# A six-stage layer kernel on one core: zone front in another order, attention tail with an earlier normalise and identity products, output in five transfers

## The chip, the cores and the metric

One core of one Trainium2 chip runs the whole program; the other cores are not used. The metric is the device time of one execution, in microseconds (us). Names: TensorE is PE (its weight loads PEld), VectorE is DVE, ScalarE is ACT, GpSimd is POOL, SyncE is SP. L12 is line 12 of the kernel before.

## What is computed

Six residual blocks run over x, 16 batches of 256 tokens, 128 channels, float32:

```python
x = x + 0.5 * _L0_ffn_ref(_layernorm(x), ...)    # 8 experts, top 2, plus a shared one
x = x + _L0_attn_ref(_layernorm(x), ...)         # 16 heads of 8, 4 key heads
x = x + 0.5 * _L0_ffn_ref(_layernorm(x), ...)
x = x + 0.5 * _L1_ffn_ref(_layernorm(x), ...)    # 8 zones, top 3 for each batch
x = x + _L1_attn_ref(_layernorm(x), ...)         # latent attention, 8 heads
x = x + 0.5 * _L1_ffn_ref(_layernorm(x), ...)
```

The zone block, which the change touches at both ends:

```python
pooled = x.mean(axis=1)
h = jnp.tanh(pooled @ W1 + b1)
probs = jax.nn.softmax(h @ W2 + b2, axis=-1)
top_p, top_i = jax.lax.top_k(probs, TOP_K)
top_w = top_p / top_p.sum(axis=-1, keepdims=True)
for e in range(N_ZONES):
    z = jax.nn.gelu(x @ Wa[e]) @ Wb[e]
    zone_outputs = zone_outputs + z * w[:, e, None, None]
return x + zone_outputs
```

## The kernel before, in words

The stages are `f0, a0, f0, f1, a1, f1` (experts, attention, experts, zones, attention, zones). x stays in SBUF as `X`, 32 tiles of 128 tokens; an expert stage works in 8 chunks of 4 tiles, attention and zone stages in 16 batches of 2 tiles. There is no scheduler: each engine has its queue written out by hand, with a function for each stage and engine (`f1_pe`, `a1_dve`, ...), and semaphores between them. An instruction stands where its function calls it, and a wait holds up everything behind it on that engine. Functions of one stage also issue work of the next; `FRONT`, `TAIL` and `ZTAIL` hand such steps over.

Precision: a product in float32 is made of three products of rounded halves, high x high, high x low, low x high. So each zone's weights (`zone_up`, `zone_down`, 1024 columns) are split into a high half, rounded by ScalarE (`split_high`, L1952), and a low half, weight minus high (`split_low`, L1976, on VectorE). Zones 6 and 7 are split in two pieces of 512 columns, the low ones on GpSimd (`low_part`, L1969). `HIGHS` is the order of the high halves; `POOL_LO` and `DVE_LO` say which engine makes which low halves, and give the counts that others wait for. `DVE_LO` is

```python
POOL_LO = (6, 7)
DVE_LO = (0, 1, 2, 3, 4, 5)
```

The zone front is the passage from the second expert stage to the first zone stage (`n == PREP_IN`):

- TensorE: the last products of the experts, products that prepare the attention's head matrices (`prep_pe_heads`, `prep_pe_out`, L1807 is their last), the turning of the last normalised chunk (`next_turn(7)`, L928), then the zones. For z = 0 to 47 (batch z // 3, k-th pick z % 3): `up(z)`, 12 matmuls (L2125), and two steps later `down(z - 2)`, 12 matmuls (L2142). `up(2)` waits for both lower halves of the hidden values of z = 0, `up(3)` for those of z = 1.
- VectorE: lower halves of zones 0 and 1, `back(7)` (residual add L699, statistics L702 and L707 of the last chunk, which waits for TensorE's turned sums), lower halves 2 and 3, `next_bias(7)` (L713, waits for GpSimd's power step), lower halves 4 and 5, `next_low(7)` (L719, L720: low part and sum of the turned chunk), `residual` (L2271, L2275), `prep_dve` (L1846, L1847), then `low(z, 0)`, `low(z, 1)` (L2293) for each z.
- ScalarE: high halves, `prep_act_heads` (L1820), `next_normed(7)` (L805), `next_copy(7)` (L814, the turned chunk's high part), `prep_act` (L1827 to L1833: head matrices, key bias, output matrix), then a table load, and for each z `gelu(z)` (L2220) and `high(z, 0)`, `high(z, 1)` (L2230).
- GpSimd: `low_part(7, 1)`, `next_power(7)` (L261, L263: variance to 1/sqrt), then waits for all high and low halves, and for each z copies the picked zone's weights to `SL` (`select`: L2394 up, L2396 down). `up(z)` waits for its copy.

The second attention (`a1`) goes batch by batch in `step(i)`, each of eight slots `m`; its tail is i = 15. Slots hold scores (L1448), `values` (L1463, sums L1472), `turn` (L1483), `back` (L1489: the normalised outputs turned), `project_out` (L1496). VectorE's `normalise(b, g)` (L1690, L1691) divides by the sums; `add` (L1698) is the residual, `x_new`. In the last step the router of the last zone stage runs between them for the first ten batches: `route_logits`, `route_softmax` (L2016 to L2018), three picks (L2024 to L2034), weights, diagonal (L2048), and TensorE's spread product (L1987) ahead of `project_out(14)`. GpSimd's `pair` (L1377) adds two blocks of exponentials. The last zone stage then starts with what is left: `turn(15, 0)`, `values(15, 1)`, `up(0)`, `turn(15, 1)`, `up(1)`, `back(15)`, `project_out(15)`.

`keep_busy(pe, o, count)` (L167) issues `count` matmuls of the identity with itself into a PSUM bank whose content isn't used. It stands at the start of both attentions (L1089, L1517) and of the expert stages (L667, L671), not in this tail.

Output: four transfers of 512 KB on SyncE's queue (L2443), each after four batches of the last stage.

## Time and profile before

| what | value |
|---|---|
| device time, median of 3 | 1439.98 us (1439.55, 1439.98, 1446.33) |
| the profiled execution's own time | 1449.88 us |
| its span, first to last instruction | 1448.1 us |
| TensorE, VectorE, ScalarE, GpSimd busy | 1393.1, 1124.1, 977.7, 637.9 us |
| mean granted TensorE clock | 0.988 |
| chain that ended last | PE 82%, DVE 9%, ACT 3%, issue 3% |
| second expert stage to zones | around 870 to 895 us of the span |
| second attention's tail | around 1260 to 1297 us |
| last output transfer issued | 1444.49 us |

How to read it: the profile is one execution, recorded instruction by instruction. Busy shares are averages; what a place is worth is read from what ended the wait there. In brackets behind a row stands how long the engine was idle before it and which instruction ended that. The granted clock is 1.00 at 2.4 GHz and 0.50 at 1.2 GHz; a value between is a stretch with both. A plain float32 matmul is recorded as two passes, and rows of the same line that follow each other are merged (x16).

### The profile page before, as it was taken

To read this page: it belongs to the slowest core of one execution; us is meant where nothing else is said; L and a number is where in the kernel's file an instruction comes from. 1 tells how busy PE (TensorE), PEld (TensorE's weight loads), DVE (VectorE), ACT (ScalarE), POOL (GpSimd) and SP (SyncE) were. 2 spreads that over 40 slices of the span, in tenths; PEclk is the share of its full clock that TensorE was granted. 3 is DMA by queue.
4 is the path that set the end of the run, shared out by engine and by line. 5 is a ranking of instruction groups with operands and counts; after the bars stand their busy time and mean duration, and the time that the engine had idled before them with its cause. 6 is when DMAs were issued, how large, how long until landed. Compare 5 with 4: busy or idle time off the path is not lost.

```text
span 1448.1 us, 26900 instructions
## 1 busy us (share of the span) xinstructions
PE 1393.1 (96%) x9296; PEld 1115.4 (77%) x9296; DVE 1124.1 (78%) x2500; ACT 977.7 (68%) x1765; POOL 637.9 (44%) x601
## 2 busy tenths in 40 slices
PE   6999999999999999999999998999989999989998
PEld 5788888766666665778888877999967777769998
DVE  7777776698888898578777786787788889856765
ACT  6666666557777776765666667877656666658886
POOL 6566666600000000146666665677512323356664
PEclk9999999999999999899999999999999999989999
DMA  6000000000000000002000001000000000000001
GB/s 184 1 2 1 1 1 1 1 1 1 1 1 1 1 1 2 1 1 90 1 16 1 15 2 58 2 2 1 1 1 1 2 2 1 2 1 2 16 16 30
DMA packets 13317, 16.82 MB, mean 12 GB/s; under 512 B 768, under 2 KB 10496, under 8 KB 12928
## 3 DMA queue, kind: packets, MB, share of 16 engines
q1 hardware_dynamic: 13184, 15.11, 3.4%
q8 instruction: 75, 1.23, 0.4%
q14 instruction: 58, 0.48, 0.1%
HBM read 13.01 MB, written 2.10 MB: 10 GB/s over the span
## 4 chain that ended last, share of the span: by engine, by line
PE 82%; DVE 9%; ACT 3%; issue 3%; POOL 1%; DMA 1%; SPq 0%; DVEq 0%; POOLq 0%; ACTq 0%
PE PS L865 19%; PE PS L892 9%; PE PS L2125 9%; PE PS L2142 8%; PE PS L1034 5%; PE PS L1054 5%; PE PS L1042 4%; PE PS L1013 2%; PE PS L1438 2%; PE PS L1463 2%; PE PS L1472 2%; PE PS L1448 1%; PE PS L1496 1%; PE PS L1420 1%; DVE AR L1242 1%
## 5 line engine op out<-in xcount | busy, mean ns | idle before, releaser
L764 POOL TENSOR_TENSOR RR<-AR,RR 128x512 fp32r<-128x512 f32 x150 | 194.1, 1294 | 136.2 <-ACT RR L793 130.7
L836 ACT ACTIVATE AR<-PS 128x512 f32<-128x512 f32 x224 | 133.9, 598 | 146.4 <-PE PS L865 143.5
L728 DVE TENSOR_TENSOR AR<-AR,PS 128x512 f32<-128x512 f32 x224 | 153.4, 685 | 101.5 <-PE PS L865 90.1
L1159 ACT ACTIVATE AR<-PS 128x512 f32<-128x512 f32 x256 | 152.3, 604 | 85.7 <-PE PS L1042 85.0
L1242 DVE TENSOR_REDUCE AR<-PS 128x2 f32<-128x512 f32 x256 | 172.3, 686 | 21.5 <-PE PS L1034 20.7
L865 PE MATMUL PS<-XHI,WG 128*128 128x512 f32 x448 | 179.4, 400 | 0.2
L865 PE MATMUL PS<-XHI,WU 128*128 128x512 f32 x448 | 175.5, 392 | 2.0 <-DVE AR L728 2.0
L734 DVE TENSOR_TENSOR AR<-AR,PS 128x512 f32<-128x512 f32 x224 | 154.0, 687 | 11.0 <-PE PS L881 2.9
L2125 PE MATMUL PS<-XHI,SL 128*128 128x256 f32 x576 | 135.1, 290 | 4.4 <-DVE XTR L2293 2.5
L2396 POOL CAST SL<-ZW 128x1024 fp32r x96 | 100.3, 1044 | 86.4 <-PE PS L2142 85.7
L2220 ACT ACTIVATE PS<-PS 128x1024 f32<-128x1024 f32 x96 | 96.8, 1009 | 58.6 <-PE PS L2125 58.3
L2125 PE MATMUL PS<-XLO,SL 128*128 128x256 f32 x576 | 133.9, 288 | 1.7 <-DVE XTR L2293 1.3
L372 POOL TENSOR_SCALAR LN<-LN 128x28 f32<-128x28 f32 (+1 forms) x2 | 0.4, 210 | 305.1 <-DVE LN L360 305.1
L1034 PE MATMUL PS<-XLO,XHI 128*128 128x512 f32 x256 | 129.5, 506 | 2.9 <-DVE AR L1242 2.4
L892 PE MATMUL PS<-RR,WD 128*128 128x512 f32 x450 | 127.1, 391 | 2.0 <-POOL RR L764 2.0
L2293 DVE SCALAR_TENSOR_TENSOR XTR<-PS,AR,RR 128x512 fp32r<-128x512 f32 x128 | 90.1, 745 | 46.2 <-ACT RR L2230 46.1
L2142 PE MATMUL PS<-XTR,SL 128*128 128x256 f32 x640 | 124.0, 283 | 0.3 <-DVE XTR L2293 0.3
L764 POOL TENSOR_TENSOR H<-AR,H 128x512 fp32r<-128x512 f32 x74 | 95.7, 1293 | 54.3 <-ACT H L793 52.5
L1584 ACT ACTIVATE AR<-PS 128x512 f32<-128x512 f32 x128 | 76.7, 603 | 46.8 <-PE PS L1448 46.1
L2394 POOL CAST SL<-ZW 128x1024 fp32r x96 | 100.3, 1044 | 16.7 <-DVE IDX L2055 6.8
L2142 PE MATMUL PS<-RR,SL 128*128 128x256 f32 x512 | 103.2, 284 | 2.3 <-DVE AR L2010 2.3
L793 ACT ACTIVATE RR<-AR 128x512 fp32r<-128x512 f32 x150 | 93.8, 625 | 16.5 <-DVE AR L734 11.8
(303 smaller groups left out, 3581.6 us busy)
## 6 DMA issues: line engine op xcount, KB each, us to landing
X<-in_x SPq DMA_DIRECT2D x4, 512.0 KB, 6.5
out_x<-X SPq DMA_DIRECT2D x4, 512.0 KB, 3.2
AR<-in_w SPq DMA_DIRECT2D x1, 1792.0 KB, 11.7
AR<-in_zone_down SPq DMA_DIRECT2D x7, 256.0 KB, 4.8
XT<-in_w SPq DMA_DIRECT2D x1, 1608.0 KB, 6.6
AR<-in_zone_up SPq DMA_DIRECT2D x6, 256.0 KB, 5.4
XT<-in_sel SPq DMA_DIRECT2D x1, 896.0 KB, 6.7
SM<-in_small SPq DMA_DIRECT2D x1, 857.5 KB, 7.0
```

The costliest lines, as they stand in the source:

```text
L728: v.tensor_tensor(PRD[:, m % 2, :], SIL[:, m % 2, :], bank(2 + m % 2), ALU.mult).then_inc(S.prod, 1)
L734: v.tensor_tensor(GAT[:, m % 2, :], PRD[:, m % 2, :], bank(4 + m // SHARED), ALU.mult).then_inc(S.gated, 1)
L764: g.tensor_tensor(HL[k % 3], GAT[:, m % 2, :], HH[k % 3].bitcast(F32), ALU.subtract).then_inc(S.h_lo, 1)
L836: act.activation(SIL[:, m % 2, :], bank(m % 2), ACT.Silu).then_inc(S.silu, 1)
L865: last = pe.matmul(out, w[i][:, m * P:(m + 1) * P], x[:, bass.ds(c * 512, 512)], start=(j == 0), stop=(j == 2))
L892: last = pe.matmul(bank(6), WD[i][:, m, :], h[k % 3], start=(m == 0 and j == 0), stop=(m == MT0 - 1 and j == 2))
L1034: pe.matmul(bank(m % 2), QS0[b % 3][:, j * SEQ + k * P:j * SEQ + (k + 1) * P], KS0[b % 3][:, 2 * gp:2 * gp + 2, :], start=True, stop=True) ...
L1159: act.activation(PT[:, g % 2, k, 2 * jp:2 * jp + 2, :], bank(2 + m % 2).rearrange("p (j q) -> p j q", j=2), ACT.Exp, scale=SC0).then_inc(S ...
L1242: v.tensor_reduce(MX[:, 2 * m:2 * m + 2], bank(m % 2).rearrange("p (h k) -> p h k", h=2), AX.X, ALU.max)\
L2125: last = pe.matmul(o, SL[:, k, 0, i, m * P:(m + 1) * P], x[:, b * SEQ:(b + 1) * SEQ], start=(j == 0), stop=(j == 2))
L2142: last = pe.matmul(bank(4 + b % 2)[:, 0:SEQ], SL[:, k, 1, i, m * P:(m + 1) * P], h[z % 3][:, at], start=(k == 0 and m == 0 and j == 0), st ...
L2394: g.tensor_copy(SL[:, k:k + 1, 0, :, :], ZW[:, bass.ds(e, 1), 0, :, :].bitcast(F32)).then_inc(S.sel_u, 1)
```

## The change

- Zone front: GpSimd makes one more low half, zone 0's, behind its last piece of zone 7; VectorE makes one half ahead of `back(7)` and four behind it, and only then `next_bias(7)`. `next_low(7)` and `residual` move behind the lower halves of z = 0, `prep_dve` ahead of them. On TensorE `next_turn(7)` moves behind `up(0)`. On ScalarE the four head copies move ahead of `next_normed(7)`, and `next_copy(7)` behind `high(0, 1)`.
- Attention tail: in the last step `normalise(14, 1)` stands in slot 3 instead of 4, ahead of the softmax. Three groups of four identity products are added: before and behind `values(15, 0)`, and before `values(15, 1)`.
- Output: five transfers, of 6, 4, 3, 2 and 1 batches.

```diff
--- before.py
+++ after.py
@@ -183,8 +183,8 @@
         N = sems("next", "chain ln var rstd nb xn tr xt")
 
         HIGHS = (6, 7, 0, 1, 2, 3, 4, 5)
-        POOL_LO = (6, 7)
-        DVE_LO = (0, 1, 2, 3, 4, 5)
+        POOL_LO = (6, 7, 0)
+        DVE_LO = (1, 2, 3, 4, 5)
         LOADS = (0, 1, 2, 6, 7, 3, 4, 5)
 
         SEMS = {kind: sems(kind, which) for kind, which in kinds.items() if kind in stages}
@@ -747,8 +747,7 @@
             links[(stages[n], "gate_chain")] = ch.n
             if to_zones(n):
                 next_low(NC - 2)
-                for e in DVE_LO[0:2]:
-                    split_low(v, n + 1, e, ST[n + 1].z_lo2)
+                split_low(v, n + 1, DVE_LO[0], ST[n + 1].z_lo2)
             back(NC - 1)
             FRONT["dve"] = names(dict(next_bias=next_bias, next_low=next_low))
 
@@ -779,6 +778,7 @@
                 chunk(c)
             if to_zones(n):
                 low_part(n + 1, 7, 1)
+                split_low(g, n + 1, 0, ST[n + 1].z_lo)
             if ahead(n):
                 next_power(g, n, NC - 1, TPC)
 
@@ -1537,8 +1537,12 @@
                         next_turn(i - 2)
                     if m == 3 and done:
                         turn(i - 1, 1)
+                    if m == 5 and i == NB - 1:
+                        keep_busy(pe, bank(1), 4)
                     if m == 5 and now:
                         values(i, 0)
+                    if m == 5 and i == NB - 1:
+                        keep_busy(pe, bank(1), 4)
                     if m == 5 and done:
                         back(i - 1)
                     if m == 6 and now:
@@ -1738,7 +1742,7 @@
                         normed(i - 2)
                     if m == 4 and next_:
                         maxima(i + 1)
-                    if m == 4 and done:
+                    if m == (3 if i == NB - 1 else 4) and done:
                         normalise(i - 1, 1)
                     if m == 3 and far:
                         head_keys(i + 2, 0)
@@ -1817,17 +1821,17 @@
             act = nc.scalar
             act.wait_ge(S.prep_pe, 1)
             act.wait_ge(ST[n - 1].z_lo2, DVE_LO.index(2) + 1)
-            act.activation(BSA[0:64, :], bank(4, 2)[0:64, :], ACT.Copy)
-
-        def prep_act(n):
-            S = ST[n]
-            act = nc.scalar
+            heads = bank(4, 2)
+            act.activation(BSA[0:64, :], heads[0:64, :], ACT.Copy)
             act.wait_ge(S.blank, 1)
-            heads = bank(4, 2)
             act.activation(BSB[64:65, :], heads[64:65, :], ACT.Copy)
             act.activation(BSB[0:64, :], heads[0:64, :], ACT.Copy).then_inc(S.prep_hi, 1)
             act.activation(B1K2[0:64, :], T.b1k[0:64, :], ACT.Copy)
             act.activation(B1K2[64:P, :], T.b1k[0:64, :], ACT.Copy).then_inc(S.prep_copy, 1)
+
+        def prep_act(n):
+            S = ST[n]
+            act = nc.scalar
             act.wait_ge(S.prep_pe, 2)
             act.activation(cg, bank(6)[:, 0:2 * H], ACT.Copy).then_inc(S.prep_copy, 1)
             act.activation(cb[0:1, :], bank(6)[0:1, 2 * H:3 * H], ACT.Copy).then_inc(S.prep_copy, 1)
@@ -2105,7 +2109,6 @@
                 if n == PREP_IN:
                     prep_pe_heads(n + 1, 1)
                     prep_pe_out(n + 1)
-                FRONT["pe"].next_turn(NC - 1)
             xh, xl = halves(n)
             three = ((0, xh), (0, xl), (1, xh))
 
@@ -2164,6 +2167,7 @@
             if resident:
                 A = TAIL["pe"]
                 A.turn(NB - 1, 0)
+                keep_busy(pe, bank(1), 4)
                 A.values(NB - 1, 1)
                 up(0)
                 A.turn(NB - 1, 1)
@@ -2172,6 +2176,8 @@
                 A.project_out(NB - 1)
             for z in range(2 if resident else 0, NZ):
                 up(z)
+                if not resident and z == 0:
+                    FRONT["pe"].next_turn(NC - 1)
                 if n == PREP_IN and z == 1:
                     prep_pe_bias(n + 1)
                     pe.wait_ge(ST[n + 1].prep_lo, 1)
@@ -2211,7 +2217,6 @@
                     prep_act_heads(n + 1)
                 for t in range(TPC):
                     FRONT["act"].next_normed(NC - 1, t)
-                FRONT["act"].next_copy(NC - 1)
                 if n == PREP_IN:
                     prep_act(n + 1)
 
@@ -2242,6 +2247,8 @@
                 gelu(z)
                 high(z, 0)
                 high(z, 1)
+                if not resident and z == 0:
+                    FRONT["act"].next_copy(NC - 1)
                 if n == PREP_IN and z == 0:
                     prep_act_bias(n + 1)
                 if z % TOP1 == 1 and z > TOP1:
@@ -2276,13 +2283,9 @@
                 route_end(ch)
 
             if not resident:
-                for e in DVE_LO[2:4]:
+                for e in DVE_LO[1:]:
                     split_low(v, n, e, S.z_lo2)
                 FRONT["dve"].next_bias(NC - 1)
-                for e in DVE_LO[4:]:
-                    split_low(v, n, e, S.z_lo2)
-                FRONT["dve"].next_low(NC - 1)
-                residual()
                 if n == PREP_IN:
                     prep_dve(n + 1)
 
@@ -2337,6 +2340,9 @@
                     stats(z // TOP1 - 2)
                 if early(n) and z % TOP1 == 1 and z >= 3 * TOP1:
                     next_copy(z // TOP1 - 3)
+                if not resident and z == 0:
+                    FRONT["dve"].next_low(NC - 1)
+                    residual()
                 if resident and z == 0:
                     A.normed(NB - 2)
                     A.add(NB - 1)
@@ -2438,10 +2444,12 @@
                     f1_sp(n)
             L = ST[-1]
             ov = out.rearrange("b (t p) h -> p (b t) h", p=P)
-            for q in range(4):
-                sp.wait_ge(L.x_new, counts(len(stages) - 1).x_new + runs[stages[-1]] // 4 * (q + 1))
-                sp.dma_start(ov[:, q * 8:(q + 1) * 8, :], X[:, q * 8:(q + 1) * 8, :]).then_inc(G.out_done, 16)
-            sp.wait_ge(G.out_done, 64)
+            ends = (0, 6, 10, 13, 15, 16)
+            for first, end in zip(ends, ends[1:]):
+                ts = slice(first * TPB, end * TPB)
+                sp.wait_ge(L.x_new, counts(len(stages) - 1).x_new + end)
+                sp.dma_start(ov[:, ts, :], X[:, ts, :]).then_inc(G.out_done, 16)
+            sp.wait_ge(G.out_done, 16 * (len(ends) - 1))
 
         @block.gpsimd
         def _(g):
```

VectorE's queue in the zone front, before (L1976 low halves, L719 and L720 chunk 7 in `next_low`, L2271 and L2275 residual, L1846 and L1847 head matrices):

```order
1155 L1976 TENSOR_TENSOR ZW<-AR,ZW 128x2x512 x2
1156 L699 TENSOR_TENSOR X<-X,PS 128x512
1157 L702 BN_STATS STAT<-X 128x6 x4
1158 L707 BN_AGGR LN<-STAT 128x2 x4
1159 L1976 TENSOR_TENSOR ZW<-AR,ZW 128x2x512 x2
1160 L713 SCALAR_TENSOR_TENSOR LN<-LN 128x4
1161 L1976 TENSOR_TENSOR ZW<-AR,ZW 128x2x512 x2
1162 L719 TENSOR_TENSOR XLO<-PS,XHI 128x512
1163 L720 TENSOR_REDUCE SM<-PS 128x2
1164 L2271 TENSOR_SCALAR LN<-LN 128x32
1165 L2275 TENSOR_SCALAR LN<-LN 128x32
1166 L1846 TENSOR_TENSOR BSA<-PS,BSA 64x1024
```

And of the changed kernel (L1980 is the low half, L1850 and L1851 the head matrices, L2296 the lower halves of the hidden values, L2278 and L2282 residual):

```order
1155 L1980 TENSOR_TENSOR ZW<-AR,ZW 128x2x512
1156 L699 TENSOR_TENSOR X<-X,PS 128x512
1157 L702 BN_STATS STAT<-X 128x6 x4
1158 L707 BN_AGGR LN<-STAT 128x2 x4
1159 L1980 TENSOR_TENSOR ZW<-AR,ZW 128x2x512 x4
1160 L713 SCALAR_TENSOR_TENSOR LN<-LN 128x4
1161 L1850 TENSOR_TENSOR BSA<-PS,BSA 64x1024
1162 L1851 TENSOR_TENSOR BSB<-PS,BSB 1x1024
1163 L2296 SCALAR_TENSOR_TENSOR XTR<-PS,AR,RR 128x512 x2
1164 L719 TENSOR_TENSOR XLO<-PS,XHI 128x512
1165 L720 TENSOR_REDUCE SM<-PS 128x2
1166 L2278 TENSOR_SCALAR LN<-LN 128x32
```

One low half is gone, the other four run without the bias step between them, and the turned chunk comes after the first lower halves of hidden values.

ScalarE's queue at the same place, before:

```order
906 L1952 ACTIVATE ZW<-AR 128x2x512 x4
907 L1820 ACTIVATE BSA<-PS 64x1024
908 L805 ACTIVATE XN<-X,LN 128x128 x4
909 L814 ACTIVATE XHI<-PS 128x512
910 L1827 ACTIVATE BSB<-PS 1x1024
911 L1828 ACTIVATE BSB<-PS 64x1024
912 L1829 ACTIVATE SM<-SM 64x1
913 L1830 ACTIVATE SM<-SM 64x1
914 L1832 ACTIVATE SM<-PS 128x256
915 L1833 ACTIVATE SM<-PS 1x128
916 L2220 ACT_TABLE_LOAD
917 L2220 ACTIVATE PS<-PS 128x1024
```

And of the changed kernel (L1827 to L1830 are the same copies, L2225 the gelu, L2235 the high halves):

```order
907 L1825 ACTIVATE BSA<-PS 64x1024
908 L1827 ACTIVATE BSB<-PS 1x1024
909 L1828 ACTIVATE BSB<-PS 64x1024
910 L1829 ACTIVATE SM<-SM 64x1
911 L1830 ACTIVATE SM<-SM 64x1
912 L805 ACTIVATE XN<-X,LN 128x128 x4
913 L1836 ACTIVATE SM<-PS 128x256
914 L1837 ACTIVATE SM<-PS 1x128
915 L2225 ACT_TABLE_LOAD
916 L2225 ACTIVATE PS<-PS 128x1024
917 L2235 ACTIVATE RR<-PS,AR 128x512 x2
918 L814 ACTIVATE XHI<-PS 128x512
```

The four head copies left the stretch between the normalised chunk (L805) and the table load, and so did the copy of the turned chunk (L814).

TensorE's queue in the attention's tail, from the last scores ahead of `values(15, 0)`, before:

```order
4067 L1448 MATMUL PS<-XLO,XTR 128x256 x4
4068 L1463 MATMUL PS<-AR,SM 32x256 x8
4069 L1489 MATMUL PS<-SM,AR 128x128 x4
4070 L1448 MATMUL PS<-XLO,XTR 128x256 x2
4071 L1472 MATMUL PS<-RRF,SM 32x256 x4
4072 L1448 MATMUL PS<-XLO,XTR 128x256 x2
4073 L1987 MATMUL PS<-AR,SM 128x96
4074 L1496 MATMUL PS<-SM,XN 128x128 x4
4075 L1483 MATMUL PS<-SM,AR 128x128 x4
4076 L1463 MATMUL PS<-AR,SM 32x256 x8
```

And of the changed kernel (L170 identity products, L1991 the spread product; the other lines are the same):

```order
4068 L1448 MATMUL PS<-XLO,XTR 128x256 x4
4069 L170 MATMUL PS<-SM 128x128 x4
4070 L1463 MATMUL PS<-AR,SM 32x256 x8
4071 L170 MATMUL PS<-SM 128x128 x4
4072 L1489 MATMUL PS<-SM,AR 128x128 x4
4073 L1448 MATMUL PS<-XLO,XTR 128x256 x2
4074 L1472 MATMUL PS<-RRF,SM 32x256 x4
4075 L1448 MATMUL PS<-XLO,XTR 128x256 x2
4076 L1991 MATMUL PS<-AR,SM 128x96
4077 L1496 MATMUL PS<-SM,XN 128x128 x4
4078 L1483 MATMUL PS<-SM,AR 128x128 x4
4079 L170 MATMUL PS<-SM 128x128 x4
```

Three groups of identity products stand around `values(15, 0)` (L1463, the first) and ahead of `values(15, 1)`; nothing else moved.

## Rows read from the trace of the kernel before

**Rows 1.** The page, busy time by engine.
```profile
PE 1393.1 (96%) x9296; PEld 1115.4 (77%) x9296; DVE 1124.1 (78%) x2500; ACT 977.7 (68%) x1765; POOL 637.9 (44%) x601
```

**Rows 2.** Windows; after the length busy us per engine, then granted clock.
```profile
881.30:882.97 1.67, 0.00 (x0) 0.03 (x1) 1.00 (x2) 1.61 (x2) 1.18 (x2) 1.00 0.00 0
886.96:889.17 2.21, 0.01 (x1) 0.00 (x0) 1.60 (x3) 2.18 (x5) 1.28 (x4) 1.00 0.00 0
889.17:893.00 3.83, 3.50 (x17) 3.54 (x18) 1.59 (x3) 2.37 (x4) 0.79 (x1) 0.56 0.02 4
...
1278.89:1292.60 13.71, 11.86 (x69) 8.03 (x70) 5.07 (x26) 3.58 (x6) 2.70 (x3) 0.51 0.00 0
```

**Rows 3.** Timeline of the zone front: start us, us, engine, line, what [idle before].
```profile
875.08 2.33 DVE L1976 TENSOR_TENSOR ZW<-AR,ZW 128x1024 fp32r<-128x1024 f32 x2
878.41 2.35 DVE L1976 TENSOR_TENSOR ZW<-AR,ZW 128x1024 fp32r<-128x1024 f32 x2
880.34 0.37 PE L1807 MATMUL PS<-SM 1*1 1x128 f32 x2
881.79 1.04 POOL L2394 CAST SL<-ZW 128x1024 fp32r x1 [3.49 <-issue]
882.97 0.35 PE L2125 MATMUL PS<-XHI,SL 128*128 128x256 f32 x1 [1.67 <-POOL SL L2394]
882.99 1.02 ACT L1828 ACTIVATE BSB<-PS 64x1024 fp32r<-64x1024 f32 x1
886.18 1.01 ACT L2220 ACTIVATE PS<-PS 128x1024 f32<-128x1024 f32 x1
887.94 1.41 DVE L2293 SCALAR_TENSOR_TENSOR XTR<-PS,AR,RR 128x512 fp32r<-128x512 f32 x2 [0.61 <-ACT RR L2230]
889.50 0.41 PE L2125 MATMUL PS<-XHI,SL 128*128 128x256 f32 x1 [2.53 <-DVE XTR L2293]
893.95 0.28 PE L2125 MATMUL PS<-XHI,SL 128*128 128x256 f32 x1
```

**Rows 4.** Timeline of the second attention's tail.
```profile
1269.40 1.16 PE L1496 MATMUL PS<-SM,XN 128*128 128x128 f32 x8
1275.76 1.98 DVE L2018 TENSOR_SCALAR AR<-AR 10x8 f32<-10x8 f32 x1
1276.68 1.07 PE L1463 MATMUL PS<-AR,SM 128*32 128x256 f32 x16 [0.84 <-ACT XF L1599]
1279.56 1.11 PE L1489 MATMUL PS<-SM,AR 128*128 128x128 f32 x4 [1.81 <-DVE AR L1691]
1282.14 0.32 DVE L2048 TENSOR_TENSOR AR<-SM,AR 10x48 f32<-10x48 f32 x2
1283.44 2.08 PE L1496 MATMUL PS<-SM,XN 128*128 128x128 f32 x8
1287.55 1.93 PE L1463 MATMUL PS<-AR,SM 128*32 128x256 f32 x16 [1.18 <-DVE X L1698]
1293.41 1.01 ACT L2220 ACTIVATE PS<-PS 128x1024 f32<-128x1024 f32 x1 [0.27 <-PE PS L2125]
```

**Rows 5.** One line's instructions: duration ns min/median/max.
```profile
L1976 DVE TENSOR_TENSOR ZW<-AR,ZW x6: 1190/1218/1965, 870.1 to 879.5; 128x1024 fp32r<-128x1024 f32 x6
...
L1969 POOL TENSOR_TENSOR ZW<-AR,ZW x1: 1290/1290/1290, 869.7 to 869.7; 128x512 fp32r<-128x512 f32 x1
...
L263 POOL TENSOR_TENSOR LN<-LN,SM x48: 715/728/1864, 86.9 to 1302.5; 128x2 f32<-128x2 f32 x32, 128x4 f32<-128x4 f32 x16
```

**Rows 6.** Chain of waits, twelve matmuls of one zone at full clock.
```profile
1430.05 1.44 PE PS L2125 x12
```

**Rows 7.** Timeline ahead of the second attention, two identity products.
```profile
1050.14 0.60 PE L170 MATMUL PS<-SM 128*128 128x128 f32 x4
```

**Rows 8.** The last output transfer: timeline of its issue, and windows of its packets.
```profile
1444.49 0.37 SPq L2443 DMA_DIRECT2D out_x<-X  x1
...
1445.40:1447.30 1.90, 0.00 (x0) 0.00 (x0) 0.00 (x0) 0.00 (x0) 0.00 (x0) 0.66 0.92 275
```

## The prediction

> **What bounds the kernel now.** I read the page's busy times first: TensorE works for 96% of the span [rows 1], so time is only to be had where it stands still, or where it runs at 1.2 GHz instead of 2.4. The granted clock, stretch by stretch, shows two such places among those that the change touches [rows 2]: in the zone front it falls at 889.17 us, after 2.21 us without a matmul, and stays at half for 3.83 us; in the second attention's tail it falls at 1278.89 us, after two idle pieces of 0.84 and 1.14 us with a short burst between them, and stays at half for 13.71 us. An idle 1.67 us at 881.30 us, with full work on both sides, left it at 2.4 GHz. The timelines say what TensorE waits for.
>
> In the front [rows 3] it stands until GpSimd's first selection copy (881.79 us), which waits for the last lower half on VectorE (L1976, until 880.76). Then `up(0)`, `up(1)`; then 2.53 us until the first lower half of the hidden values (DVE L2293), which waits for ScalarE's gelu. ScalarE is late: between the turned chunk and the gelu lie the copies of the head products (L1828 and its neighbours) and a table load. In the tail [rows 4] it waits 1.81 us for `normalise` (L1691), which stands on VectorE behind the router's softmax and first pick. One softmax step takes 1.98 us, though it has 8 columns: GpSimd's pair sum holds it up.
>
> **Part 1, zone front.** GpSimd takes lower half 0. VectorE's six cost 1.19 us each when free, the first 1.97 [rows 5]. The two ahead of `back(7)` ran in 3.1 us and were done when TensorE's turned chunk came, so taking one away there frees nothing on the path. Behind `back(7)` four halves now run in one piece from 875.1 us: 4 x 1.2 = 879.9 us, or 880.8 if GpSimd's power step (0.73 us free, 1.86 here) goes in between. Before it was 880.76. So `up(0)` starts between 882.1 and 883.0; I take 883.0, since in the old order that step did run between two halves.
>
> The gain is behind it. The chunk's turning comes after `up(0)`, and the head copies (L1827 to L1830, 2.4 us, L1828 alone 1.02) move ahead of the normalising, where ScalarE waited for VectorE. ScalarE is then done with its table load by 884.4 and the gelu starts with the end of `up(0)`, at 884.65 instead of 886.18. Gelu 1.01, the first high half 0.64, both low halves 1.41: done at 887.8, where `up(2)` starts, 1.7 us before 889.50. VectorE next does the chunk's low part and sum (1.37) and the two residual steps (some 0.7 to 1.6 beside GpSimd's copies), and only then low(1): 887.8 + 2.9 + 1.4 = 892.1 us for `up(3)`, which began at 893.83 (its second matmul is the 893.95 row). **Front: -1.7 us** on the profiled execution. Had the clock not fallen there, `up(2)` and `down(0)` at 1.44 us each [rows 6] would have put the old `up(3)` at 889.5 + 2.9 = 892.4: the order alone is worth 0.3. TensorE's idle ahead of `up(0)` grows from 1.67 to some 2.3 us (880.7 to 883.0), for the turning no longer breaks it, so a short dip may come there instead; it would put the gelu at 886.0 but still leave `up(3)` near 892.2, since VectorE is the later of the two.
>
> Ends: -2.6 (selection at 879.9) and +1.0 (below).
>
> The rows show one thing against this part. The first lower half (870.08 to about 872.0) took 1.97 us while GpSimd's own half (L1969) ran to 870.97, and 1.19 with GpSimd quiet [rows 5]: the two do not run side by side. The new half on GpSimd has 1024 columns, two of L1969's 512, so 2.6 us. The Trainium skill (SBUF — State Buffer, Who interferes with whom) says that a VectorE instruction with two inputs in SBUF and a GpSimd one that reads SBUF exclude each other for a whole instruction, and that issue order decides who blocks; by it the move shares out no work at all. The trace agrees, with 1.97 against 1.19 us. I take it that VectorE, whose half 1 is ready at 870.8, goes first.
>
> **Part 2, second attention's tail.** `normalise(14)` can run at about 1275.4, as soon as its turned sums are there, and is done by 1276.1. Four identity products are eight passes (each is recorded as two), 0.11 us apart at full clock, 0.6 us for four passes [rows 7], so 1.04 for a group. Group one fills 1275.84 to 1276.9 and delays `values` by 0.2; `values` 1.07 to 1277.9; group two to 1278.8; `back(14)` then, against 1279.56. Scores and pair sums follow to 1281.5. The route product still waits for VectorE's L2048: its chain loses the 0.65 us of the `normalise` taken out of it, and ends at 1281.8 instead of 1282.46. Then `project_out` (1.16 at full clock, as the 1269.40 row; 2.08 at half) to 1283.4, turning 0.6 to 1284.0. From there to x_new is 1.15 us (1286.36 to 1287.51 before); the third group (1.04) fits into it and costs nothing. `values(15)` start at 1285.15 instead of 1287.55, end in 2.1 instead of 3.6 us at 1287.3; `up(0)` 1.44; the gelu waits for the table load and starts at 1289.2 instead of 1293.41. **Tail: -4.2 us** [rows 2, 4] if the clock holds and fell before. Where it had not fallen before, only VectorE's 0.65 is left. Ends: -4.2 and +2.4 (last rival).
>
> **Part 3, output.** The last transfer had 512 KB; its packets take 1.9 us of the 3.6 from its issue at 1444.49 us to the end [rows 8]. Now it has one batch, 128 KB: a quarter, 0.5 us. The fourth, two batches, starts with the fourteenth add at 1441.6 and is past its packets (1.0 us at that rate) before the last one is issued. **-1.4 us**; ends 0 and -1.9. The other transfers lie beside compute.
>
> **Sum.** -1.7 - 4.2 - 1.4 = -7.3 us against the profiled 1449.88 (span 1448.1, 1.8 around it). That execution is 9.9 us above the median of the three runs, 1439.98, and a dip of the clock is the kind of loss that need not be there each time. Of its two dips here I keep the long one in the median and leave out the short one: -0.3 - 4.2 - 1.4 = -5.9, **1434.1 us**. 0.5% is 7.2 us, about what a measurement of this kernel can tell from no change.
>
> **Rivals.**
> A. Both dips are in the runs of before, and neither in those of after: -7.3, 1432.7 us; with the selection at 879.9 and the shorter transfer at its best 1431.3. For it: both are in the one trace that there is. Against: those 9.9 us.
> B. Before's median has neither: -0.3 - 0.65 - 1.4, 1437.6 us. For it: the 9.9 us, and the third run (1446.33), which lies 6.4 above the other two.
> C. GpSimd's new half goes ahead of VectorE's half 1: VectorE is free at 873.6 instead of 872.2, half 1 ends at 874.8, `back(7)` ends 1.6 later, the selection too, and `up(3)` is at about 893.4: forecast + 1.3, 1435.4 us. By the Trainium skill's rule (SBUF — State Buffer, Who interferes with whom) whichever of the two issues first has the whole instruction.
> D. Slower: the identity products don't hold the clock, and stand in TensorE's queue at half rate. Place: from 1277.9 us. At half, eight passes take 2.08 us (the 1283.44 row has as many). Group two ends at 1280.0, `back(14)` (1.11) at 1281.1, scores, sums, scores and route at their rows' half-rate times at 1284.9, `project_out` at 1287.0 instead of 1285.5, and group three passes the 1.15 us of slack by 0.9: +2.4 in the tail, and with -0.3 and -1.4 that is +0.7, 1440.7 us; where before's runs had no dip, 3.5 more, 1444.2. It decides from a granted clock of 1.2 GHz ahead of 1279 us. Against it: the added work fills just the idle pieces that came before the fall.
> That the change does not do what it says can be excluded for the order of the queues, which is shown above; that the clock obeys it cannot.
>
> **Chances.** Forecast 0.37, A 0.26, B 0.20, C 0.10, D 0.05, none of these 0.02. The range, 1431.0 to 1438.0 us, takes in A with its ends, the forecast, C and B, and leaves out D and tails of A and B. Faster by over 0.5% (below 1432.8): A and the forecast's early side, 0.33; slower by over 0.5%: 0.02; within 0.5%: 0.65.
>
> **What would show it.** Front: gelu(0) some 1.5 us ahead of where it was, counted from the selection copy; `up(2)` without a 2.5 us wait. Tail: granted clock 1.0 from 1275 to 1293 us, `back(14)` straight behind the second group, gelu(0) 4 us earlier. End: some 2.2 us from the last issue to the end. Wrong: a clock at half in the tail, a lower half of 3 us on VectorE, or a stretch outside the three places that changes by over 1 us.

## The result

The changed kernel takes 1438.67 us, the median of 20 runs (1434.22 to 1445.50), the kernel before 1441.91 in 20 runs (1438.64 to 1446.33). The ratio is 0.997, with a 95% interval of 0.9958 to 0.9982: 4.3 us less, between 2.6 and 6.1 (the two medians by themselves differ by 3.2). The three runs of before that the prediction started from, which are among the 20, had 1439.98 as their median, 1.9 below that of all; the ratio on 1439.98 is 1435.7 us, and that is what the forecast of 1434.1 is to be held against. The gain is inside 0.5%, the case that had 0.65.

The profiled execution of after took 1436.37 us (span 1434.5), against 1449.88 for that of before. Of these 13.5 us of span the three places of the change hold 8.85: front 2.88 (3.2 at gelu(9), of which 0.3 is lost again later in the stage), tail 4.62 (4.4 at gelu(0)), output 1.35. The other 4.7 come from two stretches that the change does not touch, where before's clock fell and after's fell for a shorter time or not at all: 1.3 at 36 us (3.4 us at half against none), and 3.4 near 601 us (13.7 us at half against 6.8).

### The profile page after: what moved, and what is told of

Read it like the earlier page. It is cut to its first block, busy times and chain, and to the rows that moved or that the text cites. A ratio compares the mean times of both kernels' runs of the same rounds, so it can differ in the third digit from the quotient of the medians.

```text
span 1434.5 us, 26949 instructions
## 1 busy us (share of the span) xinstructions
PE 1385.4 (97%) x9320; PEld 1111.8 (78%) x9320; DVE 1121.5 (78%) x2499; ACT 976.2 (68%) x1765; POOL 640.4 (45%) x602
## 4 chain that ended last, share of the span: by engine, by line
PE 83%; DVE 9%; issue 3%; ACT 3%; POOL 1%; DMA 1%; SPq 0%; POOLq 0%; DVEq 0%; ACTq 0%
PE PS L865 19%; PE PS L892 10%; PE PS L2128 9%; PE PS L2145 8%; PE PS L1034 5%; PE PS L1054 5%; PE PS L1042 4%; PE PS L1013 2%; PE PS L1438 2%; PE PS L1463 2%; PE PS L1472 2%; PE PS L1448 1%; PE PS L1420 1%; PE PS L1496 1%; DVE AR L1242 1%
## 5 line engine op out<-in xcount | busy, mean ns | idle before, releaser
L1242 DVE TENSOR_REDUCE AR<-PS 128x2 f32<-128x512 f32 x256 | 172.2, 685 | 21.5 <-PE PS L1034 20.7
L2128 PE MATMUL PS<-XHI,SL 128*128 128x256 f32 x576 | 134.0, 288 | 3.3 <-DVE XTR L2296 2.2
L2225 ACT ACTIVATE PS<-PS 128x1024 f32<-128x1024 f32 x96 | 96.9, 1009 | 58.3 <-PE PS L2128 58.0
L2128 PE MATMUL PS<-XLO,SL 128*128 128x256 f32 x576 | 132.9, 286 | 1.5 <-DVE XTR L2296 1.3
L2296 DVE SCALAR_TENSOR_TENSOR XTR<-PS,AR,RR 128x512 fp32r<-128x512 f32 x128 | 90.1, 745 | 48.4 <-ACT RR L2235 48.3
L2400 POOL CAST SL<-ZW 128x1024 fp32r x96 | 99.7, 1038 | 11.2 <-DVE IDX L2059 5.7
L1670 DVE TENSOR_REDUCE AR<-PS 128x2 f32<-128x512 f32 x128 | 87.3, 685 | 21.9 <-PE PS L1438 21.8
```

What stands on the lines that cost most here:

```text
L1242: v.tensor_reduce(MX[:, 2 * m:2 * m + 2], bank(m % 2).rearrange("p (h k) -> p h k", h=2), AX.X, ALU.max)\
L2128: last = pe.matmul(o, SL[:, k, 0, i, m * P:(m + 1) * P], x[:, b * SEQ:(b + 1) * SEQ], start=(j == 0), stop=(j == 2))
```

## The profile after

Line numbers are those of the changed kernel: L1980 low half, L2400 selection copy, L2128 `up`, L2225 gelu, L2296 lower halves of the hidden values, L2022 softmax step, L1991 spread product, L2451 output. First the page, busy time by engine; it answers to [rows 1].

```profile
PE 1385.4 (97%) x9320; PEld 1111.8 (78%) x9320; DVE 1121.5 (78%) x2499; ACT 976.2 (68%) x1765; POOL 640.4 (45%) x602
```

24 more matmul records (three groups of eight), and still 7.7 us less busy time: work at half clock counts for more, as `project_out(14)` does with 2.08 us before [rows 4] and 1.16 in the tail's rows below.

The timeline of the zone front, as in [rows 3]. The add that begins `back(7)` (L699), which neither kernel moves, is the zero of the comparison: 873.15 us before, 868.47 here.

```profile
866.08 1.28 DVE L1980 TENSOR_TENSOR ZW<-AR,ZW 128x1024 fp32r<-128x1024 f32 x1 [0.60 <-ACT ZW L1956]
866.22 3.37 POOL L1980 TENSOR_TENSOR ZW<-AR,ZW 128x1024 fp32r<-128x1024 f32 x1
868.47 0.69 DVE L699 TENSOR_TENSOR X<-X,PS 128x512 f32<-128x512 f32 x1 [1.11 <-PE PS L902]
870.39 4.60 DVE L1980 TENSOR_TENSOR ZW<-AR,ZW 128x1024 fp32r<-128x1024 f32 x4
871.75 1.86 POOL L263 TENSOR_TENSOR LN<-LN,SM 128x4 f32<-128x4 f32 x1
876.01 1.04 POOL L2400 CAST SL<-ZW 128x1024 fp32r x1 [2.40 <-issue]
877.20 0.36 PE L2128 MATMUL PS<-XHI,SL 128*128 128x256 f32 x1 [1.06 <-POOL SL L2400]
878.90 1.01 ACT L2225 ACTIVATE PS<-PS 128x1024 f32<-128x1024 f32 x1 [0.43 <-PE PS L2128]
882.22 0.36 PE L2128 MATMUL PS<-XHI,SL 128*128 128x256 f32 x1 [1.03 <-DVE XTR L2296]
886.02 0.36 PE L2128 MATMUL PS<-XHI,SL 128*128 128x256 f32 x1 [0.69 <-DVE XTR L2296]
```

`up(0)` comes 8.73 us after the add (9.82 before), gelu(0) 10.43 (13.03), `up(2)` 13.75 (16.35). The four halves run through in 4.60 us while GpSimd's power step (L263) takes its 1.86 beside them. The 2.53 us wait ahead of `up(2)` is 1.03, and `up(3)` has a new one of 0.69. The half on GpSimd took 3.37 us: VectorE's had started 0.14 us earlier and took 1.28, and GpSimd's needed 0.8 us more than two pieces of 512 columns at 1.29 [rows 5]. That agrees with the rule of the Trainium skill (SBUF — State Buffer, Who interferes with whom) that the prediction cited: issue order decides who waits.

The tail's timeline, as in [rows 4]; the exponential of (14, 0), the zero here, is at 1250.31 us (1257.92 before), so 7.61 is to be added for before's axis.

```profile
1268.07 1.05 PE L170 MATMUL PS<-SM 128*128 128x128 f32 x8
1270.07 1.16 PE L170 MATMUL PS<-SM 128*128 128x128 f32 x8
1271.07 0.60 PE L1489 MATMUL PS<-SM,AR 128*128 128x128 f32 x4
1274.36 0.46 PE L1991 MATMUL PS<-AR,SM 10*128 10x96 f32 x2 [1.46 <-DVE AR L2052]
1274.74 1.16 PE L1496 MATMUL PS<-SM,XN 128*128 128x128 f32 x8
1276.18 1.06 PE L170 MATMUL PS<-SM 128*128 128x128 f32 x8
1277.52 1.07 PE L1463 MATMUL PS<-AR,SM 128*32 128x256 f32 x16 [0.28 <-DVE X L1702]
1281.42 1.01 ACT L2225 ACTIVATE PS<-PS 128x1024 f32<-128x1024 f32 x1
```

On before's axis `back(14)` (L1489) starts at 1278.7 (forecast 1278.8), `values(15)` at 1285.1 (1285.15), gelu(0) at 1289.0 (1289.2). All is at full rate, and the third group ends ahead of `values(15)`, which waits for the residual anyway.

Windows around the tail and around the end of the first attention; after the length busy us per engine, then granted clock.

```profile
1268.10:1285.00 16.90, 14.38 (x142) 11.62 (x141) 9.85 (x38) 8.81 (x15) 7.42 (x8) 1.00 0.00 1
600.60:607.40 6.80, 6.80 (x35) 6.80 (x34) 5.43 (x24) 4.73 (x14) 1.21 (x2) 0.50 0.00 0
```

The last output transfer is issued at 1432.32 us, and the span ends at 1434.5: 2.2 us, as forecast.

```profile
1432.32 0.37 SPq L2451 DMA_DIRECT2D out_x<-X  x1
```

## The experiments

Medians are of 8 to 12 runs (5 for the last) beside runs of before on the same chip. "Fall" is a stretch at half clock, in us. The trace columns are in us from the add L699 (front) and from the exponential of (14, 0) (tail).

| kernel | up(0) | gelu(0) | up(2) | up(4) | fall in the front | gelu(8) of the last stage | fall in the tail | mean clock |
|---|---|---|---|---|---|---|---|---|
| before | 9.82 | 13.03 | 16.35 | 23.68 | 3.4 at 889.7 | 60.06 | 13.7 | 0.988 |
| after | 8.73 | 10.43 | 13.75 | 20.50 | none | 55.47 | none | 0.997 |
| e5 (old front, old tail) | 9.83 | 12.62 | 15.94 | 23.20 | 3.4 at 884.3 | 56.03 | none | 0.999 |
| e7 (old front, identities) | 9.83 | 12.61 | 15.93 | 21.76 | none | 57.74 | 6.8 | 0.995 |
| e8 (bias between) | 9.83 | 11.53 | 14.85 | 21.60 | 3.4 at 872.9 | 55.45 | none | 0.998 |
| e12 (head copies behind) | 8.73 | 12.52 | 15.84 | 23.98 | 6.8 at 887.9 | 56.80 | 3.4 | 0.991 |
| e6 (no half on GpSimd) | 8.74 | 10.44 | 13.76 | 20.51 | none | 55.48 | none | 1.000 |
| e9 (identities near 600) | 8.73 | 11.30 | 14.62 | 20.78 | 3.4 at 877.3 | 56.79 | 3.4 | 0.996 |
| e13 (chunk later) | 8.74 | 11.17 | 14.56 | 20.71 | 3.4 at 877.4 | 55.45 | none | 0.999 |
| e14 (both) | 8.73 | 10.43 | 13.83 | 19.66 | none | 56.76 | 3.4 | 0.999 |

### One part alone: front, normalise, identities, output

`e1_front` is the changed kernel with the tail and the output as before. The other three are the kernel before with one piece of the change each: the earlier `normalise` (e3), the three identity groups (e4), the five transfers (e5).

> The kernel before with the zone front's new order alone (GpSimd half, head copies, chunk 7 behind up(0)). Theory (order): up(3) comes some 2.9 us earlier against the profile of before, of which 1.2 to 1.7 is the short dip that before's trace has; without a dip in either the gain is 1.2 to 2.0 us, span shift read at the first gelu of z = 6. Rival (dip): the gain is the dip alone, so runs of equal clock differ by under 0.5 us. Time: ratio 0.998 to 0.9995 by the first.

> The kernel before with normalise(14, 1) one slot earlier and no identity products. Theory (VectorE's chain is the wait): back(14) starts 1.5 to 1.8 us earlier and the first gelu of the last stage 0.65 us earlier where the clock is the same in both; the dip in the tail may still come. Rival (the clock is all): nothing below 0.3 us unless the dip disappears, then 3.5 to 4.2 us. Time: ratio 0.999 to 1.0 by the first, 0.997 by the second.

> The kernel before with the twelve identity products alone. Theory (the identities hold the clock, the dip is in few of before's runs): no dip in the tail, no run of it with half clock near 1279 us; the first gelu of the last stage at most 0.5 us later than in a run of before without a dip; ratio 0.999 to 1.0005. Rival (before's runs mostly have the long dip): ratio about 0.9975, 3.5 us faster. Second rival (identities stand in the way): 1 to 2 us slower, ratio 1.001.

> The kernel before with the output in five transfers alone. Theory: the last transfer's packets take 0.5 us instead of 1.9, so the end comes 1.4 us after its issue earlier than before: 2.2 us from the last issue to the end instead of 3.6; ratio 0.999. Rival (a fixed cost rules, or the fourth transfer is still under way): 3.0 us or more from issue to end, ratio 1.0.

Measured: e1 1441.46 us, ratio 0.9991 (0.9977 to 1.0005); e3 1444.53, 1.0009 (0.9990 to 1.0028); e4 1440.85, 0.9992 (0.9978 to 1.0006); e5 1440.96, 0.9988 (0.9972 to 1.0004). Every interval holds 1: single parts of 1 to 3 us are too small for whole times that move by several us with the clock. The traces tell more. e1 repeats after's front to 0.01 us up to `up(4)`. In e3 `back(14)` starts 1.88 us earlier against the exponential of (14, 0) than in e5 (19.76 against 21.64), a little more than the 1.5 to 1.8 that were expected. e5 has 2.26 us from its last residual add to the end, where the old output has 3.61: the transfers give 1.36 (3.59 against 2.23 from the last issue to the end). e4 and e5 both have gelu(8) at 56.03, without a fall: the identities cost nothing. After's 55.47 leaves 0.56 for `normalise`. e3 has it too, but a fall of 10.2 us put gelu(8) at 59.43. All three kernels here with the old front have the 3.4 us fall in it that before has; e1 has not, but it has one of 3.4 us at 956 us, later in the zone stage.

### The old front with identity products: order or clock?

```diff
                     pe.wait_ge(ST[n + 1].prep_lo, 1)
+                    keep_busy(pe, bank(5), 8)
```

> The kernel before with eight identity products on TensorE behind up(1) in the zone front, in the 2.5 us in which it waits for the first lower half of the hidden values. Theory one (the old front loses some 0.9 us to the half clock that comes after that wait and the rest of 2.9 us to its order): no stretch at half clock from 884 to 893 us; from the add of back(7) to gelu(9) 39.0 to 39.3 us (39.55 to 40.13 in the four traces of the old front, 36.97 in the new one); whole time 0.5 to 1.0 us under the kernel before. Theory two (the clock is most of the front's gain): gelu(9) at 37.0 to 37.5, whole time 2 to 2.5 us under. Theory three (identity products don't hold the clock here): a half-clock stretch of 3.4 us as before, gelu(9) at 39.6 or more.

Measured: 1440.81 us, ratio 0.9992 (0.9974 to 1.0009). The trace of e7 around the front, TensorE's rows and a window:

```profile
881.29 0.48 PE L1813 MATMUL PS<-SM 1*128 1x128 f32 x2
881.71 2.05 PE L170 MATMUL PS<-SM 128*128 128x128 f32 x16
...
884.00:893.00 9.00, 9.00 (x76) 9.00 (x77) 4.23 (x6) 7.42 (x11) 4.90 (x6) 1.00 0.00 0
```

The clock stays at 2.4 GHz. gelu(9) comes at 38.22 us: less than theory one's 39.0, more than theory two's 37.5. So the fall was worth 1.44 us (e5 against e7, both with the old order), more than the 0.9 of theory one, and 1.26 up to gelu(9) is the order (e7 against after, 38.22 to 36.96).

### The bias step between the low halves

```diff
-                for e in DVE_LO[1:]:
+                for e in DVE_LO[1:3]:
                     split_low(v, n, e, S.z_lo2)
                 FRONT["dve"].next_bias(NC - 1)
+                for e in DVE_LO[3:]:
+                    split_low(v, n, e, S.z_lo2)
```

> The changed kernel with next_bias(7) between the second and the third of the four lower halves behind back(7), as in the kernel before. Theory one (the selection's 1.1 us came from the unbroken run): the last lower half ends and the first selection copy starts 0.9 to 1.2 us later against the add of back(7), gelu(0) at 11.4 us instead of 10.4 and gelu(9) at 37.9 instead of 37.0; whole time 1 us above the changed kernel. Theory two (the bias step in between costs nothing, since the selection waits for something else or the rest of VectorE's queue makes up for it): gelu(9) stays at 37.0 to 37.2.

Measured: 1439.01 us, ratio 0.9978 (0.9957 to 1.0000). VectorE and GpSimd in e8:

```profile
870.51 2.33 DVE L1980 TENSOR_TENSOR ZW<-AR,ZW 128x1024 fp32r<-128x1024 f32 x2
...
871.88 1.86 POOL L263 TENSOR_TENSOR LN<-LN,SM 128x4 f32<-128x4 f32 x1
...
873.77 0.16 DVE L713 SCALAR_TENSOR_TENSOR LN<-LN 128x4 f32<-128x4 f32 x1 [0.93 <-POOL LN L263]
873.85 2.35 DVE L1980 TENSOR_TENSOR ZW<-AR,ZW 128x1024 fp32r<-128x1024 f32 x2
```

Theory one holds. VectorE stands 0.93 us for GpSimd's power step with two halves still to do, and `up(0)`, gelu(0) and `up(2)` are all 1.10 us later than in after. The fall at 872.9 cost nothing here, for `up(4)` is 1.10 us behind after's as well. There e8 is only 0.16 us ahead of the old order (21.60 against 21.76): without the unbroken run of low halves, the rest of the new order is worth little there. That does not make the unbroken run alone the gain, as the next experiment shows.

### The head copies

e12 is the changed kernel with the four copies (L1827 to L1830) behind the normalising steps (cut at the dots; the copies themselves lie between).

```diff
             act.activation(BSA[0:64, :], heads[0:64, :], ACT.Copy)
+
+        def prep_act(n):
+            S = ST[n]
+            act = nc.scalar
+            heads = bank(4, 2)
             act.wait_ge(S.blank, 1)
...
-
-        def prep_act(n):
-            S = ST[n]
-            act = nc.scalar
             act.wait_ge(S.prep_pe, 2)
```

> The changed kernel with ScalarE's four head copies (2.4 us) behind the four normalising steps, as before. Theory one (what is left of the front's order gain beside the unbroken low halves is these copies): gelu(0) waits for them and starts 2 to 2.6 us later from the add of back(7), 12.4 to 13.0 instead of 10.4; gelu(9) 1 to 2.5 us later, 38.0 to 39.4 instead of 37.0. Theory two (they are hidden, and the later turning of the chunk gives the gain): gelu(0) at 10.4 to 10.8 and gelu(9) at 37.0 to 37.3.

Measured: 1441.85 us, ratio 0.9995 (0.9980 to 1.0010). gelu(0) at 12.52 (10.43 + 2.09), `up(2)` at 15.84: theory one for gelu(0). Inside the wait of 3.11 us ahead of `up(2)` the clock falls, for 6.8 us, so gelu(9), at 40.44, missed its range of 38.0 to 39.4, and what the copies cost behind `up(2)` without the fall is not read from this trace.

At gelu(0), which lies ahead of that fall, the two moves can be set side by side. It is at 12.61 in the old order (e7), 11.53 with the copies moved and the bias step in between (e8), 12.52 with the unbroken halves and the copies behind (e12), and 10.43 with both (after). So the unbroken run is worth 1.10 us with the copies out of the way and 0.09 with them in it, and the copies are worth 2.09 with the unbroken run and 1.08 without: once one of the two waits ahead of gelu(0) is short, the other decides. Of the 2.18 us at `up(2)` the new order gives 0.9 back by `up(4)`, where `next_low` and `residual` now stand between two lower halves. An estimate for e12 without its fall, with after's 6.75 us from `up(2)` to `up(4)`, is 22.6 at `up(4)`, 0.8 behind the old order.

### Is the half on GpSimd worth anything?

```diff
-        POOL_LO = (6, 7, 0)
-        DVE_LO = (1, 2, 3, 4, 5)
+        POOL_LO = (6, 7)
+        DVE_LO = (0, 1, 2, 3, 4, 5)
```

with both halves ahead of `back(7)` on VectorE again, and four behind it.

> The changed kernel with zone 0's low half back on VectorE, which again makes two ahead of back(7); four unbroken ones stay behind it. Theory one (the gain of the front is the order of the queues, GpSimd's half is worth nothing): the two low halves ahead of back(7) take 1.2 us each with GpSimd only beside the first, back(7)'s add (L699) starts where it did, and from that add to gelu(0) it is 10.4 us, to gelu(9) 37.0, as in the changed kernel; whole time within 0.5 us of the changed kernel. Theory two (the half on GpSimd frees VectorE): the add comes 0.6 to 1.2 us later against TensorE's last down product, and the whole time is 0.6 to 1.2 us longer. The half on GpSimd took 3.37 us in the changed kernel; without it nothing there waits for GpSimd.

Measured: 1439.86 us, ratio 0.9980 (0.9961 to 1.0000). The front agrees with after's to 0.01 us, and the add L699 comes 271.11 us after the stage's first turned chunk, against 271.04 to 271.18 in the other traces without a fall near 600 us. So far nothing is gained or lost by the half on GpSimd.

```profile
864.21 3.09 DVE L1980 TENSOR_TENSOR ZW<-AR,ZW 128x1024 fp32r<-128x1024 f32 x2
...
867.28 0.69 DVE L699 TENSOR_TENSOR X<-X,PS 128x512 f32<-128x512 f32 x1
```

Later in the stage it costs something. From the add L699 to gelu(47), the last of the stage, it is 158.72 us in e6 and 159.06 in after (159.98 in e7, the old order), so the order of the queues keeps its 1.26 to the end of the stage in e6, the front as changed keeps 0.92, and the half on GpSimd loses 0.34. The place is the router's pick L2029 on VectorE, 78.65 us behind the add. First after, then e6:

```profile
947.12 1.06 DVE L2029 SCALAR_TENSOR_TENSOR AR<-AR,SM 16x8 f32<-16x8 f32 x1
947.12 1.04 POOL L2400 CAST SL<-ZW 128x1024 fp32r x1
949.77 0.36 PE L2128 MATMUL PS<-XHI,SL 128*128 128x256 f32 x1 [0.48 <-DVE XTR L2296]
```

```profile
945.26 1.04 POOL L2402 CAST SL<-ZW 128x1024 fp32r x1 [0.33 <-issue]
945.94 0.36 DVE L2029 SCALAR_TENSOR_TENSOR AR<-AR,SM 16x8 f32<-16x8 f32 x1
```

In both the pick ends with a weight copy of GpSimd; in after the copies stand 0.30 us earlier, the pick meets the start of one instead of the end, takes 1.06 us instead of 0.36, and TensorE waits 0.48 behind it. The pick takes 1.06 or 1.07 us in all eight traces with the half on GpSimd and 0.36 or 0.37 in all six without. Of the 0.70 lost there after has 0.36 back two steps later. Why one more instruction on GpSimd shifts its copies there is left open. e1 and e9, both with that half, also have a fall of 3.4 us at 956 us, close behind this place; none of the six without it has one.

### The changed kernel without its identity products

e10 takes out the three `keep_busy(pe, bank(1), 4)` lines.

> The changed kernel without its three groups of identity products; the earlier normalise stays. Theory one (the identity products hold the clock in the tail in most executions, and are hidden): the clock falls to half around 1272 to 1280 us more often than in the changed kernel; where it falls for 13.7 us, gelu(0) and gelu(8) of the last stage come 4 us later from the exponential of (14,0): 59.5 instead of 55.5; the median of the whole time is 0.5 to 2 us above the changed kernel, and the mean granted clock lower. Theory two (the fall comes at random and the identity products don't matter): gelu(8) at 55.5 in a trace without a fall, the median within 0.5 us of the changed kernel.

Measured: 1440.64 us, ratio 0.9981 (0.9962 to 1.0000), mean clock of its 12 runs 0.9948 against 0.9964 in after's 20. That is on theory one's side. But its trace has no fall in the tail: with gelu(8) at 55.46 against e5's 56.03 it shows what `normalise` alone is worth, 0.57 us. Its clock was lost elsewhere:

```profile
600.40:620.90 20.50, 20.50 (x99) 20.50 (x99) 11.42 (x47) 11.10 (x27) 1.21 (x2) 0.50 0.00 1
```

Over all traces with a tail without identities (before, e1, e3, e5, e7, e10) the clock fell in four of six, for 3.4 to 13.7 us; with them (after, e4, e6, e8, e9, e12, e13, e14) in three of eight, for 3.4 each. The three all begin 24.4 to 24.8 us after the exponential of (14, 0), behind the wait for the spread product, which none of the groups covers. e14's rows:

```profile
1272.30 0.46 PE L1993 MATMUL PS<-AR,SM 10*128 10x96 f32 x2 [1.44 <-DVE AR L2054]
1272.68 1.78 PE L1498 MATMUL PS<-SM,XN 128*128 128x128 f32 x8
...
1275.11 1.70 PE L170 MATMUL PS<-SM 128*128 128x128 f32 x8
...
1273.00:1276.40 3.40, 3.40 (x19) 3.40 (x18) 1.05 (x5) 0.00 (x0) 2.02 (x2) 0.50 0.00 0
```

There the third group runs at half rate and is not hidden; the fall costs 1.3 us (56.76 against 55.46). At the place that the groups cover, falls begin 20.9 to 23.9 us behind the exponential in four of the six traces without identities and in none of the eight with them. That the identities make falls rarer or shorter is likely, and not shown: one trace for each kernel is too few, and seven of those eight have the earlier `normalise` as well, which by itself removes the wait of 1.8 us ahead of `back(14)`. Identities with the old `normalise` (e4) had no fall, the new `normalise` without identities one of 10.2 us in e3 and none in e10: the two causes are not separated.

### Two versions meant to be better

e9 adds identity products where the clock falls near 600 us.

```diff
                     if i == NB and m in (7, 10):
+                        pe.wait_ge(S.exp, NS0 * NB)
+                        keep_busy(pe, turned_in(2 + m // 10), 3 if m == 7 else 2)
                         turn_in(n + 1, 2 + m // 10)
```

e13 takes VectorE's work out from between the first two pairs of lower halves, and ScalarE's `next_copy` goes from z = 0 to z = 1 as well.

```diff
                 if n == PREP_IN:
                     prep_dve(n + 1)
+                residual()
...
-                if not resident and z == 0:
+                if not resident and z == 1:
                     FRONT["dve"].next_low(NC - 1)
-                    residual()
```

e14 has both.

> The changed kernel with three and two identity products ahead of the two last turned chunks that end the first attention (L486), where one trace of before and one of the changed kernel have a half-clock stretch of 13.7 and 6.8 us from 601 to 603 us on. If small products and one wait of 0.66 us make the clock fall there and the identity products hold it: no half-clock stretch from 600 to 615 us, a mean clock of 0.998 or more in most executions, and a whole time 0.5 to 2 us under the changed kernel. If they don't: the stretch is there in some executions as before, and the time is 0 to 1.1 us longer by the added 1.3 us of TensorE work, of which 0.66 fits into the wait.

> A version meant to be better: the changed kernel with the residual step right behind the head matrices on VectorE, where that engine stands idle for 3.1 us before the first lower half of the hidden values, and with the low part, sum and copy of the last turned chunk behind z = 1 instead of z = 0. Theory one (up(3) waits in the changed kernel for a VectorE that has 2.5 us of other work between the lower halves of z = 0 and z = 1): up(3) starts with the end of down(0), without its wait of 0.69 us; gelu(9) 0.7 to 0.9 us earlier from the add of back(7), 36.1 to 36.3 instead of 37.0; whole time 0.7 to 0.9 us under the changed kernel. Theory two (the work pushes the lower halves of z = 2 instead, and up(4) waits): gelu(9) stays at 36.8 to 37.0.

> A version meant to beat both kernels: the last front with the chunk's work behind z = 1 and, ahead of the two last turned chunks of the first attention, the three and two identity products. Theory one (both are real): up(3) follows down(0) with no wait; in a trace without a fall of the clock in the front gelu(9) comes 36.1 to 36.3 us after the add of back(7), not 37.0; no half-clock stretch from 600 to 615 us; mean granted clock 0.997 or more; whole time 1437.5 us or less, 0.5 to 1.5 under the changed kernel. Theory two (the last front gives nothing): gelu(9) at 36.9 to 37.0 without a fall. Theory three (the clock near 600 us falls by chance and the five products don't hold it): a stretch at half there, or a share of executions with a mean clock below 0.995 like the changed kernel's, 7 of 20.

Measured: e9 1438.29 us, ratio 0.9968 (0.9952 to 0.9985); e13 1438.25, 0.9973 (0.9957 to 0.9990); e14 1437.07, 0.9958 (0.9943 to 0.9972). e13 missed: gelu(9) at 37.17, for the clock fell at 877.4 and the lower halves were no longer what `up(3)` waited for. With the same fall e9, in after's order, has `up(4)` at 20.78 against 20.71. e14, with no fall there, shows the step: `up(4)` at 19.66, 0.84 before after's, and gelu(9) at 36.12 instead of 36.96. e14's front:

```profile
876.33 0.49 DVE L2280 TENSOR_SCALAR LN<-LN 128x32 f32<-128x32 f32 x1
...
879.50 1.41 DVE L2299 SCALAR_TENSOR_TENSOR XTR<-PS,AR,RR 128x512 fp32r<-128x512 f32 x2 [1.69 <-ACT RR L2237]
...
881.92 1.41 DVE L2299 SCALAR_TENSOR_TENSOR XTR<-PS,AR,RR 128x512 fp32r<-128x512 f32 x2 [1.02 <-ACT RR L2237]
883.25 0.68 DVE L719 TENSOR_TENSOR XLO<-PS,XHI 128x512 fp32r<-128x512 f32 x1
```

The residual step stands in what was idle time, and nothing but ScalarE now holds the second pair up. e14 is 6.1 us under before (4.0 to 8.2) in five runs, the best of all; its interval overlaps after's, so that it beats after by time is not shown, only that its front does in the trace.

Near 600 us the clock fell in seven of the twelve traces without the five products and in neither of the two with them. No execution of e9 or e14 (17) has a mean clock below 0.996, while 7 of after's 20 are below 0.995. But the 12 of e4, without the products, lie at 0.995 and above, so this too is a strong hint and no proof. The products cost nothing there: 67.02 and 67.01 us from the first turned chunk to the first residual add of the second expert stage, 66.98 to 67.05 in five traces with neither fall nor products.

## Why the prediction was right, and where not

- **Front.** It took the first selection as unmoved (`up(0)` at 883.0, of a range from 882.1), "since in the old order that step did run between two halves". This is the step that failed: VectorE had not only run the bias step there, it had waited 0.93 us for GpSimd's power step, as a row of before's trace says:

```profile
878.33 0.16 DVE L713 SCALAR_TENSOR_TENSOR LN<-LN 128x4 f32<-128x4 f32 x1 [0.93 <-POOL LN L263]
```

  Without that wait `up(0)` is 1.10 us earlier, as e8 shows by putting it back; before's `up(0)` [rows 3] is 9.82 us behind its add at 873.15, after's 8.73. In e8 the rest of the forecast's steps come out, counted from that add: gelu(0) 11.50 forecast and 11.53 measured, `up(2)` 14.65 and 14.85, `up(3)` 18.95 and 18.65. The rest of the order was sized at 0.3 and is worth 0.16 at `up(4)`; order together -1.26 instead of -0.3 at gelu(9), and -0.92 for the front as changed by the end of the stage. That GpSimd's half shares out no work was right; that it costs 0.34 us later was not foreseen.
- **The clock in the front.** Worked out at 1.4 us, measured at 1.44 (e5 against e7) to 1.92 (before against e7). The mechanism was right, but the forecast left it out of the median. The prediction read the fall as 3.83 us from 889.17; it is the 3.4 us at 889.7 of the table. All four traces of the unchanged old front have it, 15.6 to 16.5 us behind the add; of the new one only e12 has it there, with the head copies back in their old place. In three with the new front (e8, e9, e13) a 3.4 us fall came 4 to 9 us behind the add, around the wait for the selection, as the text had warned; it cost 0.3 us at `up(4)` in e9 and nothing in e8.
- **Tail.** VectorE's chain: -0.65 forecast, -0.56 measured. The fall: 3.5 forecast, 4.03 measured for 13.7 us (60.06 against 56.03). Every step of the sum, from `back(14)` to gelu(0), came within 0.2 us in after's trace. What failed is the choice to keep the long fall in the median: of the six traces without identities two have none, and four have from 3.4 to 13.7 us. Read against traces with the same `normalise` and no fall, the falls cost 1.7 us on the mean of these six, and 0.5 on the mean of the eight with identities.
- **Output.** -1.4 forecast, -1.36 measured.
- **The sum.** Without any fall the parts give -0.92 - 0.56 - 1.36 = -2.8 us. A straight line through time against mean granted clock meets full clock at 1438.3 us (fit error 0.3) for 97 executions of before, and at 1435.3 (0.5) for after's 20: -3.0, the same within the errors. The means of these executions, 1442.5 and 1439.0 at mean clocks of 0.9945 and 0.9964, lie 3.5 us apart, so that some 0.5 goes with the clock; the 4.3 of the ratio has an interval that holds all of these. The forecast of -5.9 had too much in the tail, 3.5 us for a long fall that is in some traces only, and too little in the front, of order (0.3 against a net 0.92) and clock (nothing against 1.4) alike. That these errors go opposite ways, and the sum lands in its range, is in part luck.
- **The signs.** gelu(0) came 2.89 us behind the selection copy instead of 4.39, the 1.5 that were named, and 2.2 us from the last issue to the end. One sign of being wrong came too: two stretches outside the three places changed by over 1 us, 1.3 at 36 us and 3.4 near 601. They are falls in code that the change leaves alone.
- **Rivals.** A needed both falls in every run of before; they are in some. B (neither fall, -2.35) had the right kind of answer and the same mis-sized front; corrected, it is the -2.8 above. C did not happen: VectorE's half went first, by 0.14 us. D did not happen in after's trace, at the place it named, but a small form of it did some 4.5 us further on in e9, e12 and e14: the third group at half rate, 1.3 us.

## What to carry to other kernels

A short step in a queue is to be priced by what it waits for, in the order in which it stands: 0.16 us of bias step cost 1.10 because its producer was on another engine and still busy. A wait that ends ahead of a later one is worth nothing until the later one is gone: the unbroken halves gave 0.09 at gelu(0) with the copies in the way and 1.10 without them. A profile is one execution: where the clock falls in places that have nothing to do with the edit, give each fall a share of runs instead of keeping or dropping it whole, and measure the edit by intervals between two events that no part of it moves, which repeated here to 0.01 us while whole times spread over 11 us in either kernel. Carry the interval to the end of the stage: 0.34 us of the front's gain was lost 70 us behind it. A wait that is removed from TensorE's queue uncovers the next one: look there for the next fall.
